# A two-layer graph network on one core: node phase in steps of two groups, with x and the output biases added by accumulating transfers

### Which function is being tuned?

```python
def L0(x, src, dst, edge_attr, ...):
    msg_in = concatenate([x[src], x[dst], edge_attr], axis=-1)
    h = relu(msg_in @ msg_W1 + msg_b1)
    messages = h @ msg_W2 + msg_b2
    aggregated = segment_sum(messages, dst, num_segments=x.shape[0])
    u = relu(concatenate([x, aggregated], axis=-1) @ upd_W1 + upd_b1)
    updated = u @ upd_W2 + upd_b2
    return layer_norm(x + updated, ln_gamma, ln_beta)

def L1(x, src, dst, edge_attr, u, ...):
    h = relu(concatenate([x[src], edge_attr], axis=1) @ W1a + b1a) @ W1b + b1b
    agg = segment_sum(h, dst) / maximum(count(dst), 1.0)[:, None]
    h2 = concatenate([x, agg, u[0] for every node], axis=1)
    return relu(h2 @ W2a + b2a) @ W2b + b2b

h = maximum(layernorm(x), 0.0);  x = x + L0(h, ...)
h = maximum(layernorm(x), 0.0);  x = x + L1(h, ...)
```

### What does the change do?

A step of the node phase handles a pair of groups (1024 nodes), and PSUM is four tensors of 128 x 1024 in place of eight of 128 x 512. Evacuations of a pair are one instruction each. One batch of statistics with 36 columns serves x, t and x1 of a pair and the edge streams. ScalarE does the norm of x with the ReLU in it; the norm of t, gamma and beta become two instructions per tile on VectorE (`affine`). x is added to x1, and the output biases to xn and to x1, by accumulating transfers that GpSimd issues; the bias products are gone. GpSimd's multiplications by gamma and its additions of pairs are gone too, but for one of each edge group. The lists of edges stay in SBUF as whole arrays, and their transfers for each edge group are gone. The loops are written out as plain Python loops. The edge phase keeps its instructions, in other buffers.

```diff
 # buffers
-        bank = [ctx.enter_context(nc.psum_tensor(f"bank{k}", big, F32)) for k in range(8)]
-        hT_ps, v0_ps, v1_ps, o_ps, d_ps = bank[0:5]
-        a_ps = bank[5:8]
+        psT, psU, psV, psD = (ctx.enter_context(nc.psum_tensor(f"ps{k}", [P, PAIR], F32)) for k in "TUVD")
+        n_x, n_x1 = take(4), take(4)
+        n_xn, n_t, n_x1n, n_out = take(2), take(2), take(2), take(2)
+X, T, X1, XS, XD, ET, NORM_COLS = 0, 8, 16, 24, 28, 32, 36
 # TensorE: no bias product
             def rows_product(ps, bias, parts, weights):
-                if bias is not None:
-                    pe.matmul(ps[:, :], ones3[:, :], bias_rows[:, bias, :], start=True, stop=False)
...
+            def pair_product(ps, weights, row, h, src):
+                for half_ in range(2):
+                    part = slice(half_ * GROUP, (half_ + 1) * GROUP)
+                    last = product(ps[:, part], weights, h, [(row, src[:, part])])
+                return last
...
+                p = s + 1
+                if pair(p):
+                    pe.wait_ge(N["xn"], p + 1)
+                    transposes(psT, n_xn[p % 2], PAIR_TILES).then_inc(N["hT_ps"], 1)
...
+                p = s - 2
+                if pair(p):
+                    pe.wait_ge(N["v0T"], p + 1)
+                    pe.wait_ge(N["v1T"], p + 1)
+                    if pair(p + 2):
+                        pe.wait_ge(N["t"], p + 2 + 1)
+                    for half_ in range(2):
+                        rows_product(psD, [n_v0T[p % 2], n_v1T[p % 2]], W2bs, TILES * half_, TILES).then_inc(N["o_ps"], 1)
+                p = s + 1
+                if pair(p):
+                    pe.wait_ge(N["hT"], p + 1)
+                    pair_product(psU, upd_W1s, 0, 0, n_hT[p % 2]).then_inc(N["u_ps"], 1)
+                p = s - 1
+                if pair(p):
+                    pe.wait_ge(N["x1n"], p + 1)
+                    transposes(psT, n_x1n[p % 2], PAIR_TILES).then_inc(N["h1T_ps"], 1)
...
+                p = s + 1
+                if pair(p):
+                    pe.wait_ge(N["uT"], p + 1)
+                    rows_product(psD, [n_uT[p % 2]], upd_W2s, 0, PAIR_TILES).then_inc(N["d_ps"], 1)
+                p = s - 1
+                if pair(p):
+                    pe.wait_ge(N["h1T"], p + 1)
+                    pair_product(psV, W2as, 0, 1, n_h1T[p % 2]).then_inc(N["v1_ps"], 1)
+                    pair_product(psU, W2as, 0, 0, n_h1T[p % 2]).then_inc(N["v0_ps"], 1)
 # ScalarE
+                p = s + 1
+                if pair(p):
+                    act.wait_ge(S["norms"], p - 2 + 3)
+                    norm(p - 2, X, PAIR_TILES, n_xn[p % 2], n_x[p % 4]).then_inc(N["xn"], 1)
+                p = s - 2
+                if pair(p):
+                    relu(n_v1T[p % 2][:, :], psV[:, :], b2a_full[:, 1:2]).then_inc(N["v1T"], 1)
+                    relu(n_v0T[p % 2][:, :], psU[:, :], b2a_full[:, 0:1]).then_inc(N["v0T"], 1)
...
+                p = s - 1
+                if pair(p):
+                    act.wait_ge(S["norms"], p + 1 + 3)
+                    norm(p + 1, X1, PAIR_TILES, n_x1n[p % 2], n_x1[p % 4]).then_inc(N["x1n"], 1)
 # VectorE
-                    norm(node_norms, b.ring(2), 0, n_xn[g.ring(4)], n_x[g.ring(4)]).then_inc(N["xn"], 1)
-                    dve.tensor_tensor(tiles(n_xb[g.ring(4)]), tiles(n_x[g.ring(4)]), beta_b.unsqueeze(1).broadcast_to([P, TILES, P]),
-                                      ALU.add).then_inc(N["xb"], 1)
+            def affine(b, first, n, t, dst, z, z_done, zb):
+                r = b % 2
+                for j in range(n):
+                    c = first + j
+                    last = dve.scalar_tensor_tensor(out=tile(t, j), in0=tile(t, j), scalar=an.mean[r][:, c:c + 1],
+                                                    in1=gamma_b, op0=ALU.subtract, op1=ALU.mult)
+                    if j % TILES == TILES - 1:
+                        last.then_inc(z, 1)
+                for j in range(n):
+                    c = first + j
+                    if j % TILES == 0:
+                        dve.wait_ge(z, z_done - (n - 1 - j) // TILES)
+                    last = dve.scalar_tensor_tensor(out=tile(dst, j), in0=tile(t, j), scalar=an.rstd[r][:, c:c + 1],
+                                                    in1=beta_b, op0=ALU.mult, op1=ALU.add)
+                last.then_inc(zb, 1)
...
+                p = s - 1
+                if pair(p):
+                    dve.wait_ge(S["norms"], p + 3)
+                    if pair(p - 4):
+                        dve.wait_ge(n_x1_stored[p % 4], landed(p - 4, 4))
+                        dve.wait_ge(N["out"], p - 4 + 1)
+                    affine(p, T, PAIR_TILES, n_t[p % 2], n_x1[p % 4], N["z"], 2 * (p + 1), N["zb"])
...
+                p = s
+                if pair(p):
+                    dve.wait_ge(N["d_ps"], p + 1)
+                    dve.wait_ge(n_hb_in[p % 2], landed(p, 2))
+                    dve.tensor_tensor(n_t[p % 2][:, :], n_xn[p % 2][:, :], psD[:, :], ALU.add).then_inc(N["t"], 1)
+                    dve.wait_ge(N["t"], p + 1)
+                    last = stats(an, s, T, PAIR_TILES, n_t[p % 2])
...
+                p = s - 1
+                if pair(p):
+                    dve.wait_ge(n_x1_in[p % 4], landed(p, 4))
+                    last = stats(an, s, X1, PAIR_TILES, n_x1[p % 4])
 # GpSimd
-                    over_tiles(n_scaled[s], n_that[s], gamma_b, ALU.mult).then_inc(N["scaled"], 1)
-                    pool.tensor_tensor(n_x1[g.ring(8)][:, :], n_scaled[s][:, :], n_xb[g.ring(4)][:, :], ALU.add
-                                       ).then_inc(N["x1"], 1)
+            def add_in(dst, src, semaphore):
+                pool.dma_start(dst, src, accum_op=ALU.add).then_inc(semaphore, 16)
+            def wide(row, n):
+                return wide_rows[row:row + 1, 0:n].broadcast_to([P, n])
...
+                p = s - 1
+                if pair(p):
+                    pool.wait_ge(N["zb"], p + 1)
+                    add_in(n_x1[p % 4][:, :], node_rows(x, p), n_x1_in[p % 4])
...
+                p = s - 2
+                if pair(p):
+                    pool.wait_ge(N["x1n"], p + 1)
+                    pool.wait_ge(n_x1_stored[p % 4], landed(p, 4))
+                    add_in(n_x1[p % 4][:, :], wide(B2B, PAIR), n_x1b_in[p % 4])
+                p = s + 1
+                if pair(p):
+                    pool.wait_ge(N["hT_ps"], p + 1)
+                    add_in(n_xn[p % 2][:, :], wide(UPD_B2, PAIR), n_hb_in[p % 2])
+                e = k
+                if even and edge(e):
+                    pool.wait_ge(A["sd_ps"], e + 1)
+                    add_in(a_xdn[e % 2][:, :], wide(UPD_B2, GROUP), a_hb_in[e % 2])
 # SyncE: transfers that are gone
-                    sp.dma_start(srcidx[r][:, :], idx_cols(src_cols, f)).then_inc(a_idx_in[r], 16)
-                    sp.dma_start(dstidx[r][:, :], idx_cols(dst_cols, f)).then_inc(a_idx_in[r], 16)
-                sp.dma_start(map_idx[r][:, :], idx_cols(rowidx_d, m)).then_inc(map_set_in[r], 16)
-                sp.dma_start(map_rows[r][:, :], idx_cols(edge_row_d, m)).then_inc(map_set_in[r], 16)
```

More of the change, by code:

```diff
@@ L31, with landed @@
 GROUP = TILES * P
+PAIR_TILES = 2 * TILES
+PAIR = 2 * GROUP
 LN_EPS = 1e-5
 NO_ROW = 1 << 20
[L36 to L89, removed]
+X, T, X1, XS, XD, ET, NORM_COLS = 0, 8, 16, 24, 28, 32, 36
+def landed(i, ring=1, dmas=1):
+    return 16 * dmas * (i // ring + 1)
 def build(nc, x, edge_attr_T, src_cols, dst_cols, next_cols, dst_rows, prev_rows,
-          bias_columns, bias_rows_f, free_rows, msg_W1, msg_W2, upd_W1, upd_W2, W1a, W1b, W2a, W2b, out):
+          bias_columns, free_rows, wide_rows, msg_W1, msg_W2, upd_W1, upd_W2, W1a, W1b, W2a, W2b, out):
     n_nodes, D = x.shape
-    NG = -(-n_nodes // GROUP)
-    EG = src_cols.shape[0]
+    NP = -(-n_nodes // PAIR)
+    EG = src_cols.shape[1]
     n_edges = EG * GROUP
-    assert D == P and NG > 12 and EG >= 8
+    assert D == P and NP > 12 and EG >= 8
     x1_table = nc.dram_tensor("x1_scratch", [n_nodes + n_edges, D], F32, kind="Internal").ap()
@@ L128, in build @@
         eps = sb("eps", [P, 1])
+        one = sb("one", [1, 1])
         free_b = sb("free_b", [P, 3, P])
@@ L195, in build @@
[L195 to L202, removed]
@@ new lines, in build, with row_room @@
+        a_xsn, a_mT, a_uT = a_room[14:17]
+        a_t, a_same = sb("a_t", [P, GROUP]), sb("a_same", [P, GROUP])
+        def row_room(k, dt=F32):
+            return sb(f"row{k}", [EG, GROUP], dt)[:, :]
+        half = [room[k // 2][:, (k % 2) * GROUP:(k % 2 + 1) * GROUP] for k in range(54)]
+        v_half = 2 * room.index(n_v0T[0])
+        o_half = 2 * room.index(n_out[0])
+        samer, count, through, count2, ones_r, zeros_r, count3, rcount = (
+            half[k][0:EG, :] for k in (v_half, v_half + 1, v_half + 2, v_half + 3,
+                                       v_half + 4, v_half + 5, v_half + 6, v_half + 7))
@@ new lines, in build, with take_half @@
```

(194 more changed lines are left out.)

1200 lines of the change are left out of this document (476 added, 724 removed).

### Where does the old version spend its time?

How to read it: one execution, slowest core, us unless ns; L and a number is a source line. 1 busy time by engine, 2 the same in 40 slices (tenths; PEclk the granted TensorE clock), 3 DMA queues, 4 the chain that set the end, 5 groups by cost and what they waited for, 6 DMA issues and landing times.

```text
span 2544.9 us, 41584 instructions
## 1 busy us (share of the span) xinstructions
PE 2363.4 (93%) x11377; PEld 1448.4 (57%) x11377; DVE 2257.5 (89%) x7877; ACT 1633.7 (64%) x3585; POOL 1994.5 (78%) x1772
## 2 busy tenths in 40 slices
PE   2699999999999999999999999999996999999997
PEld 1366566566556656656655655655654555555554
DVE  4899999999999999999999999999994777667764
ACT  1477777777777777777777777777775333433332
POOL 2778888888888887788888888888865888888876
PEclk8699999999999999999999999999998999999999
DMA  9234333433433433433334334334333444434442
GB/s 78 85 105 123 125 110 121 127 110 118 127 110 118 127 111 119 125 111 119 125 111 125 119 116 127 113 118 129 112 102 107 146 131 135 138 125 134 134 132 79
DMA packets 295154, 300.88 MB, mean 118 GB/s; under 512 B 122695, under 2 KB 175445, under 8 KB 294924
## 3 DMA queue, kind: packets, MB, share of 16 engines
q1 hardware_dynamic: 254972, 246.57, 32.6%
q0 software_dynamic: 37632, 50.10, 7.1%
q10 hardware_dynamic: 2320, 1.57, 0.2%
HBM read 170.07 MB, written 129.55 MB: 118 GB/s over the span
## 4 chain that ended last, share of the span: by engine, by line
POOL 50%; issue 29%; PE 16%; DMA 2%; SPq 1%; DVE 1%; POOLq 1%; ACT 0%; ACTq 0%; DVEq 0%
POOL room L1057 17%; PE bank L509 12%; POOL room L1054 12%; POOL row_map_scratch L1124 6%; POOL map_rows L1140 6%; POOL room L1080 6%; PE bank L520 3%; POOL out L1064 2%; POOL room L1113 1%; PE bank L503 1%; DMA edge_row_scratch<-edge_row 1%; DMA room<-x_scratch,srcidx 1%; SPq L320 0%; SPq L335 0%; POOLq L278 0%
## 5 line engine op out<-in xcount | busy, mean ns | idle before, releaser
L672 ACT ACTIVATE room<-room,nn_shift,nn_rstd 128x128 f32<-128x128 f32 x1568 | 623.5, 486 | 30.3 <-DVE nn_shift L817 30.3
L1054 POOL TENSOR_TENSOR room<-room,free_b 128x512 f32<-128x512 f32 x343 | 440.5, 1284 | 157.3 <-ACT room L672 152.9
L509 PE MATMUL bank<-room,W2as 128*128 128x512 f32 x1176 | 546.0, 593 | 1.2 <-DVE room L1012 1.2
L520 PE MATMUL bank<-W2bs,room 128*128 128x128 f32 x3920 | 501.7, 281 | 6.1 <-DVE room L1035 4.7
L520 PEld LDWEIGHTS bank<-W2bs,room 128*128 128x128 f32 x3920 | 459.4, 193 | 53.4 <-issue 47.5
L797 DVE BATCH_NORM_STATS2 nn_stats<-room 128x6 f32<-128x128 f32 x2352 | 471.5, 273 | 4.9 <-POOL room L1080 4.7
L659 ACT ACTIVATE room<-bank,b2a_full 128x512 f32<-128x512 f32 x490 | 314.8, 684 | 176.9 <-PE bank L509 176.9
L659 ACT ACTIVATE room<-bank,cols 128x512 f32<-128x512 f32 x392 | 263.6, 685 | 254.1 <-PE bank L509 251.7
L658 ACT ACTIVATE room<-bank 128x512 f32<-128x512 f32 x588 | 332.7, 592 | 122.9 <-PE bank L503 121.6
L503 PE MATMUL bank<-ident,room 128*128 128x128 f32 x2352 | 341.8, 275 | 73.0 <-DVE room L823 72.2
L503 PEld LDWEIGHTS bank<-ident,room 128*128 128x128 f32 x2352 | 283.4, 142 | 209.1 <-issue 166.3
(11 more groups left out here) (90 smaller groups left out, 3247.1 us busy)
## 6 DMA issues: line engine op xcount, KB each, us to landing
x_scratch<-room SPq DMA_DIRECT2D x245, 256.0 KB, 3.5
room<-x SPq DMA_DIRECT2D x196, 256.0 KB, 2.8
out<-room SPq DMA_DIRECT2D x196, 256.0 KB, 3.9
room<-edge_attr_T SPq DMA_DIRECT2D x98, 256.0 KB, 3.6
room<-same_scratch SPq DMA_DIRECT2D x98, 256.0 KB, 3.8
room<-x_scratch SPq DMA_DIRECT2D x49, 256.0 KB, 2.9
room<-rcount_scratch SPq DMA_DIRECT2D x49, 256.0 KB
room<-x,srcidx POOLq DMA_INDIRECT x196
```

Source lines behind the costliest of these rows:

```text
L509: last = pe.matmul(ps[:, :], weights[:, row, h * P:(h + 1) * P], part[:, :], start=(k == 0), stop=(k == len(parts) - 1))
L520: last = pe.matmul(tile(ps, j), tile(part, j), weights[:, h, :], start=(bias is None and h == 0), stop=(last_of and (bias is None or j == ...
L672: last = act.activation(tile(dst, j), tile(src, j), ACT.Identity, bias=norms.shift[r][:, c:c + 1], scale=norms.rstd[r][:, c:c + 1])
L1054: return pool.tensor_tensor(tiles(dst), tiles(src), row.unsqueeze(1).broadcast_to([P, TILES, P]), op)
```

### What were the times without the change?

| | |
|---|---|
| Time, median of 3 (lowest to highest) | 2548.54 us (2548.37 to 2549.01) |
| The profiled execution: time, span | 2547.43 us, 2544.9 us |
| Mean granted clock of TensorE (share of full speed) | 0.982 |
| PE, DVE, ACT, POOL busy in the span | 93%, 89%, 64%, 78% |
| Instructions of PE, DVE, ACT, POOL | 11377, 7877, 3585, 1772 |
| Bytes moved, mean rate | 300.88 MB, 118 GB/s |

### What happened to the run time?

The edit cost 18.9% of the run time.

The kernel after the change takes 3030.89 us (median of 4, 3030.24 to 3036.06) against 2548.78 us (median of 4) of the kernel before: a ratio of 1.189, with a 95% interval of 1.187 to 1.192. It is 482 us slower, where 159 us less were forecast. The edge phase has hardly a part in it. The last addition into `n_out` began at 1953.8 us before (so the node phase reached further than the 1905 us given ahead of the prediction) and begins at 2431.2 us after. That is 477 us in the node phase; the rest of the span grew from 591 to 598 us.

The account below looks back on a forecast made before the run. VectorE was taken to bound the kernel before, with TensorE's 16.5 us a step the new floor. Steps of 17.3 us, 1.6 us less in 98 steps, save 157 us with the edge phase unchanged: 2390 us, range 2300 to 2510.

Parts of the forecast that it names:

- VectorE bounds the kernel before: Node phase of the kernel before: VectorE busy 1381 of 1400 us between 300 and 1700 us, TensorE following with 1345.
- VectorE was put at 14 to 15 us a step: Node phase after the change: estimate of VectorE's work for a step of two groups, 14 to 15 us.
- the 0.20 that was carried over: VectorE, node phase: 20 added affine instructions of 128x128 for two groups, at 0.200 us each, 4.0 us.
- TensorE was put at 16.5 us: Node phase: TensorE loses bias products of 127.6 us, leaving 1217 us, or 16.5 us a step, the new floor.
- ScalarE at 14.5: Node phase: ScalarE, which takes the norm of x in place of that of t, put at 14.5 us a step.
- the edge phase stays as it is: Edge phase, behind the node phase: claimed to stay as it is, with no change in its time.
- the small instructions on statistics get cheaper: VectorE, node phase: short statistics instructions (nn_diff's 70.9 us in 148) come half as often, without GpSimd's wide additions beside them.
- The step of 17.3 us: Node phase: products, evacuations and norms wait for one another, so 17.3 us a step; 1.6 us less in 98 steps, 157 us.
- The strongest way to a slower kernel: Node phase: x's transfer lands late, VectorE stands still 4 to 5 us a step; 19.7 us steps, 2625 us; slower: 0.11.
- The load of the transfers: DMA queues: 1.5 MB more accumulating transfers a step; queues at 33% and 7% would reach 60 to 80%, landings get later.

### Why was the prediction wrong?

The main cause of the slowdown is the place of a transfer in GpSimd's program. The output bias of layer 1 is added to x1 by an accumulating transfer that GpSimd issues behind four gathers and four map transfers of each step, some 12 us after VectorE has finished the work that x is added to, and VectorE's first instruction of the next step waits until it has landed, 7.5 us later. The turn of 25.4 us through VectorE, GpSimd and the transfer sets the step, and no engine is busy in it for more than three quarters. With this transfer issued ahead of the gathers, and the same bytes moved, the kernel took 2664 us in place of 3031: 367 of the 482 us.

The way from 2549 to 3031 us in four parts, each from a difference of measured times:

| part | us |
|---|---|
| relief of the engines: no biases, x for one tile of eight, against before (2277.8 - 2548.8) | -271 |
| landing of the other seven tiles of x (2420.1 - 2277.8) | +142 |
| bias transfers, with GpSimd's order mended (2663.6 - 2420.1) | +243 |
| the place of the bias transfer in GpSimd's order (3030.9 - 2663.6) | +367 |

The parts are taken in this sequence; another sequence would share out the last three somewhat differently. The first two rest on a kernel that was timed once. The last two rest on one whose executions took 2645 to 2683 us, so they hold to about 20 us. The 243 us are not landings alone: GpSimd's waits for the store of x1 (99 us from 300 to 1700 us) are in them, and so is whatever the lower clock of TensorE cost (0.95 there, 0.97 without biases, 1.00 before), which no run separates. Of the 271 us, some 47 come from an earlier start: the first addition into `n_out` begins at 76.4 us, and began at 123.7.

Point by point:

- That VectorE bounds the kernel before, and that the change relieves it, was right. VectorE was put at 14 to 15 us a step and has 16.0; its affine instructions cost 0.27 us of its time each, not the 0.20 that was carried over from the statistics instruction of the same width (122.3 us for 448, which is 0.27), and that makes 1.5 us for 20 of them. TensorE was put at 16.5 us and ScalarE at 14.5; in the kernel without biases and with x for one tile of eight they have 16.0 and 14.2. In the kernel after the change TensorE has 18.2, at a granted clock of 0.89; it waited for VectorE and did not set the step.
- That the edge phase stays as it is was right, within 7 us.
- That the small instructions on statistics get cheaper was right, and more so than was said. The one for the differences took 479 ns for 12 columns before and takes 224 ns for 36.
- The step of 17.3 us, and with it 2390 us, is the step that failed. It was TensorE's busy time of 16.5 us with 0.8 us put on for waiting. For the engines alone it was good enough: 16.6 us were measured with the accumulating transfers all but gone. But the change had put transfers into the loop from one step to the next, and the sum held neither their landing nor what GpSimd does ahead of their issue. The step came out at 25.0 us, in which VectorE stood still for 9.0, 7.9 of them for the bias of layer 1; the forecast left it about 3 (17.3 less 14 to 15). The kernel's text showed both: the bias transfer stands behind eight gathers and map transfers in GpSimd's step, and the wait for it ahead of VectorE's first instruction of the next. The eight issues could be priced from the trace of before, where one takes about 1.3 us with its gap; the landing of an accumulating transfer could not.
- The strongest way to a slower kernel was named as a late landing of x, 4 to 5 us of standstill a step, 2625 us in all. The mechanism, a landing late because of GpSimd's gathers, was right, and the transfer and the size were wrong: VectorE waited 7.9 us a step for the bias of layer 1 and 0.8 us for x. The chance of 0.11 for it was too small, as was its time: the path was not followed through GpSimd's program.
- The load of the transfers was put at 60 to 80% of the DMA engines, and 67% was measured. The prediction said that landings get later and gave that no price of its own. x lands 5.6 us after its issue in the kernel after, and after 7.9 us where the mended order squeezes the same bytes into steps of 20.6 us and the DMA engines are busy for 79% of the time. Load alone does not account for it: without the biases, at 55%, x lands after 5.6 us too, and with the bias of x1 for one tile of eight, at 63%, after 6.4. What else sets it stays open. The expectation for both biases issued early, 2300 to 2400 us where 2664 were measured, failed by the same omission.

Open: whether the landings could be hidden by a pipeline that is one step deeper. It was not tried. Nor was the bias by a product, as in the kernel before, in the steps of two groups.

### What carries over to other kernels?

When a transfer takes over work that an engine did between two stages, write down the loop from one step to the next: what the transfer waits for, what its queue's engine issues ahead of it, its landing, and who waits for it. A sum of busy times is a floor, and here the loop was 25.4 us over a floor of 16.6. Issue a transfer that someone waits for in the next step ahead of those that nobody waits for soon; this moves no byte more and was worth 367 us here. Look at what the early transfer itself must wait for, since its queue's engine stands still for that too.

### What did the runs show of the hardware?

An accumulating transfer takes about twice as much of the DMA engines' time for each byte as a plain one. Here are the queues of the kernel without bias transfers, then of the one that also has x for one tile only:

```profile
q1 hardware_dynamic: 131052, 245.60, 29.9%
q0 software_dynamic: 51744, 101.48, 20.7%
```

```profile
q1 hardware_dynamic: 131052, 245.60, 33.1%
q0 software_dynamic: 51744, 56.53, 10.3%
```

The 44.95 MB by which they differ took 20.7% of 2420.0 us less 10.3% of 2276.0 us, 267 us of all 16 engines, or 5.9 us for each MB. The biases, 115.62 MB between the kernel after (38.5% of 3029.5 us) and the one without them, come to 5.8 us for each MB. The plain transfers of q1 take 3.1 us (33.1% of 2276.0 us for 245.60 MB), 2.9 in the kernel after and 3.4 in the one before. The queue that GpSimd issues is not the reason: in the kernel before, without any accumulating transfer, it took 3.6 us for each MB (7.1% of 2544.9 us for 50.10 MB). The Trainium skill, page "Collectives: The Full Stack", section "The bandwidth ceiling: the fold count and why AG ≠ RS ≠ AR", says of the reduction in a collective that it runs at half the rate of a copy because the addition reads two sources. The 1.9-fold cost here agrees with that ratio; no run here shows the reason.

The bias rows are 4 KB in memory and are read anew for each partition, so a constant that is the same for all 128 partitions costs as much as new data: 115.62 MB for two rows.

VectorE's short instructions were drawn out by additions and multiplications of GpSimd that ran beside them. In the kernel before, the one into nn_diff took 178 ns at best, 298 in the median and 1142 at most: in the 74 of 148 cases in which one of GpSimd's ran beside it, it took at least 400 ns, in the other 74 at most 190. After the change, with GpSimd's wide additions gone but for one in two steps, its successor of three times the width takes 220, 223 and 282 ns. The two kernels with early biases show it by order alone. There GpSimd's addition for an edge group falls beside that instruction in some steps, as in this one (start us, length us):

```profile
1025.43 1.70 DVE L656 TENSOR_TENSOR an_diff<-an_stats 128x36 f32<-128x36 f32 x1
1025.46 1.58 POOL L926 TENSOR_TENSOR a_room<-a_room 128x512 f32<-128x512 f32 x1
```

With both biases early it took 1.30 to 2.02 us in the 9 of 67 cases with the addition beside it, and at most 0.24 us in the others. The Trainium skill, page "SBUF — State Buffer", section "Who interferes with whom", says that a VectorE instruction with two inputs in SBUF contends with a GpSimd instruction that reads SBUF, over the one pair of ports that they share. The instruction into nn_diff or an_diff has two such inputs, and the traces agree.
